# Context keys and values of the last cross-attention made in an early stage and kept in DRAM; expert results gathered inside that attention

### What is the reference?

```python
# layer 0, experts: every token goes to 2 of 8 experts, each with a capacity of 1024
topv, topi = jax.lax.top_k(softmax(xt @ wg), 2)
disp = disp.at[topi, pos_c].add(xk)              # scatter of the tokens to expert slots
y = einsum('ech,ehm->ecm', relu(einsum('ecm,emh->ech', disp, w1) + b1), w2) + b2
out = sum(gate[..., None] * y[topi, pos_c], axis=1)
# layer 2, experts: every token goes to 1 of 8
out = max_prob * (silu(a) * g @ w2[chosen])      # x = x + out
# layer 3, attention; x is the context (the kernel's input), latents the tokens
xn = layernorm(x, ln_x_g, ln_x_b)
ln = layernorm(latents, ln_l_g, ln_l_b)
q = ln @ Wq.T
kv = concatenate([xn @ Wkv.T, ln @ Wlkv.T], axis=1)
k, v = kv[..., :INNER], kv[..., INNER:]          # 2 heads of 64
attn = einsum('bhid,bhjd->bhij', rmsnorm(q) * SCALE, rmsnorm(k))
out = softmax(where(full_mask, attn, -max)) @ v  # then @ Wo.T + bo
```

### What does the change do?

The context's statistics, keys and values are made in layer 0's expert phase, between the scatters: GpSimd computes the power of the statistics after scatter 15, and the eight powers of the groups after scatters 20, 25, ..., 55. The context's load moves to the small loads at the start. Keys and values (1232 KB each) are written to DRAM ahead of layer 0's first slot loads, and read back into SBUF behind the first two slot loads of layer 2's expert loop. Phase 6 is gone. Layer 3's attention gathers the expert results itself, two sequences a step, three steps ahead, and adds them to `X` ahead of its layernorm statistics; the mask is also made there. Some buffers move.

```diff
-        PH3C, PH3X = 6, 7
-        kc = raw[:, 0:NB * S2]
-        vc = raw[0:S2, 2560:2560 + NB * D].rearrange("p (b d) -> p b d", d=D)
-        ctxn = work[0:S2, 0:NB * DC].rearrange("p (b c) -> p b c", c=DC)
-        maskb = raw[:, 6656:6656 + NB * S2]
+        PH3X = 6
+        kc_made = raw[:, 4096:4096 + NB * S2]
+        vc_made = raw[0:S2, 0:NB * D].rearrange("p (b d) -> p b d", d=D)
+        kc = work[:, 0:NB * S2]
+        vc = xall[0:S2, 0:NB * D].rearrange("p (b d) -> p b d", d=D)
+        kc_kept = nc.dram_tensor("kc_kept", (P, NB * S2), F32, kind="Internal").ap()
+        vc_kept = nc.dram_tensor("vc_kept", (S2, NB, D), F32, kind="Internal").ap()
+        ctxn = work[0:S2, 2560:2560 + NB * DC].rearrange("p (b c) -> p b c", c=DC)
+        maskb = raw[:, 3328:3328 + NB * S2]
         wkv, wl, wo3 = l3w[0:DC, 384:640], l3w[:, 0:384], l3w[:, 640:768]
-        s3c = stage[6 % 2]
-
-        stats_c = w2[0:S2, :, :, :].rearrange("p a c d -> p (a c d)")
+        s3c = stage[0]
...
         def context_stats_dve(dve, s):
-            dve.wait_ge(loads.ctxn, 32)
+            dve.wait_ge(loads.ctxn, 16)
...
-            pool.tensor_tensor(rsc, vec, mhalf[0:S2, 0:NB], ALU.pow)
+            pool.tensor_tensor(rsc, vec, mhalf[0:S2, 0:NB], ALU.pow).then_inc(s.c_rs, 1)
...
         def ctx3_pe(pe):
             s = s3c
-            phase_start(pe, PH3C)
+            pe.wait_ge(const.ctx_go, 1)
...
-            phase_end(pe)
+            pe.wait_ge(s.qk, NG)
+            pe.wait_ge(s.v_sb, 2 * NG)
+            pe.wait_ge(s.kt_sb, NG + 1)
+            pe.sem_inc(const.ctx_done, 1)
...
         def ctx3_act(act):
             s = s3c
-            phase_start(act, PH3C)
+            act.wait_ge(const.ctx_go, 1)
...
-        def ctx3_pool(pool):
+            act.sem_inc(const.ctx_done, 1)
+
+        def ctx3_pow(pool, n):
             s = s3c
-            phase_start(pool, PH3C)
-            clear_last_phase(pool, PH3C)
-            for n in range(NG):
-                gather2(pool, n)
-                pool.wait_ge(s.sr, n + 1)
-                pool.tensor_tensor(sr2[0:S2, :], sr[0:S2, :], mhalf[0:S2, 0:8], ALU.pow).then_inc(s.sr2, 1)
-            phase_end(pool)
+            pool.wait_ge(s.sr, n + 1)
+            pool.tensor_tensor(sr2[0:S2, :], sr[0:S2, :], mhalf[0:S2, 0:8], ALU.pow).then_inc(s.sr2, 1)
 
         def ctx3_dve(dve):
             s = s3c
-            phase_start(dve, PH3C)
+            dve.wait_ge(const.ctx_go, 1)
+            context_stats_dve(dve, s)
             dve.wait_ge(loads.l3, 16 * 9)
+            dve.wait_ge(s.c_rs, 1)
             dve.tensor_tensor(l3g[:, 5:6], l3g[:, 4:5], l3g[:, 6:7], ALU.mult)
...
-            dve.tensor_scalar(maskb, mask8[:, :], -1.0, FLT_MAX, ALU.add, ALU.mult)
-            back2_dve(dve)
-            phase_end(dve)
-
-
-
-
-
-
-        s3 = stage[7 % 2]
+            dve.sem_inc(const.ctx_done, 1)
...
+            def gather(m, u):
+
+                at_least(pool, s.first_added, 2 * (m - 1))
+                pool.tensor_copy(slot_now[:, u, :], slot_out[:, ds(m * g3, g3)]).then_inc(s.slots_now, 1)
+                hold(pool, s.slots_now, m + 1)
+                for k in range(g3):
+                    pool.indirect_dma_start(arrived3[:, u, k, :], None, slots_y,
+                                            bass.IndirectOffsetOnAxis(ap=slot_now[:, u, k:k + 1], axis=0))\
+                        .then_inc(loads.gathered[2 + u], 16)
+
+            gather(0, 0)
+            gather(1, 1)
             for h in range(2):
                 other = slice((1 - h) * HD, (2 - h) * HD)
                 pool.memset(qT3[h][other, :], 0.0).then_inc(s.zeroed, 1)
                 pool.wait_ge(s.zeroed, h + 1)
             rstds(0, 0)
+            gather(2, 0)
+            pool.wait_ge(loads.kv3, 16 * 4)
...
-            steps(pool, step, N3 + 1, 4, 3)
+                if within(n, 0, N3 - 3):
+                    gather(n + 3, 1 - u)
+
+            steps(pool, step, N3 + 1, 4, 5)
...
+            dve.wait_ge(loads.ctxn, 32)
+            dve.tensor_scalar(maskb, mask8[:, :], -1.0, FLT_MAX, ALU.add, ALU.mult).then_inc(s.mask, 1)
+            hold(dve, s.mask, 1)
+
             def stats(n, u):
 
+                dve.wait_ge(loads.gathered[2 + u], 16 * (n - u) + 32)
+                for i in range(g3):
+                    x = tile(n * g3 + i)
+                    dve.scalar_tensor_tensor(out=x, in0=arrived3[:, u, i, :], scalar=gtop[:, 0, ds(n * g3 + i, 1)],
+                                             in1=x, op0=ALU.mult, op1=ALU.add).then_inc(s.first_added, 1)
+                hold(dve, s.first_added, (n + 1) * g3)
                 ln_stats(dve, s, n, u, g3)
...
+            if f.layer == 0:
+                pool.sem_inc(const.ctx_go, 1)
             front_pool(pool, f)
...
                     c = k * NB + b
                     pool.indirect_dma_start(slots_x, bass.IndirectOffsetOnAxis(ap=slot_in[:, c:c + 1], axis=0),
                                             tokens[:, b, :], None).then_inc(loads.scattered, 16)
+                    if f.layer == 0 and c == 15:
+                        context_stats_pool(pool, s3c)
+                    if f.layer == 0 and c >= 20 and c % 5 == 0 and c < 60:
+                        ctx3_pow(pool, (c - 20) // 5)
 
...
-        def back2_dve(dve):
-
-            for q in range(4):
-                before = 16 * NB if q < 2 else 0
-                dve.wait_ge(loads.gathered[q], before + 16 * 8)
-                for b in range(q * 8, q * 8 + 8):
-                    dve.scalar_tensor_tensor(out=X[:, b, :], in0=tokens[:, b, :], scalar=gtop[:, 0, b:b + 1],
-                                             in1=X[:, b, :], op0=ALU.mult, op1=ALU.add)
...
             weights(1, 1)
+            sp.wait_ge(s3c.kt_sb, NG + 1)
+            sp.dma_start(kc_kept, kc_made).then_inc(loads.kv3, 16)
+            sp.wait_ge(s3c.v_sb, 2 * NG)
+            sp.dma_start(vc_kept, vc_made).then_inc(loads.kv3, 16)
+            sp.sem_inc(const.ctx_done, 1)
             sp.wait_ge(loads.scattered, 16 * f.scatters)
             load(0, 0)
             load(1, 1)
...
             attn_fold_pe(pe, attn[1])
+            pe.wait_ge(s.gate_step, SLOTTED[0])
+            ctx3_pe(pe)
...
             attn_fold_act(act, attn[1])
+            ctx3_act(act)
...
             all_stored(pool, f, N0 // 2, N0 // 2)
+            pool.wait_ge(loads.kv3, 16 * 2)
+            pool.wait_ge(const.ctx_done, 4)
+            pool.sem_clear(range(s3c.bn.num, s3c.x.num + 1))
             phase_end(pool)
 
         def sorted0_dve(dve, f):
             s = f.s
             sorted_front_dve(dve, f)
+            dve.wait_ge(s.xall, NG)
+            ctx3_dve(dve)
...
             load(0, 0)
             load(1, 1)
+            sp.wait_ge(loads.kv3, 16 * 2)
+            sp.dma_start(kc, kc_kept).then_inc(loads.kv3, 16)
+            sp.dma_start(vc, vc_kept).then_inc(loads.kv3, 16)
...
-            context_stats_pool(pool, f.s)
...
-            context_stats_dve(dve, s)
...
+            sp.dma_start(ctxn, t["ctx"].rearrange("b s c -> s b c")).then_inc(loads.ctxn, 16)
...
-            sp.dma_start(ctxn, t["ctx"].rearrange("b s c -> s b c")).then_inc(loads.ctxn, 16)
+            sp.wait_ge(loads.ctxn, 16)
             sp.dma_start(mask8[:, :], t["mask"].partition_broadcast(P)).then_inc(loads.ctxn, 16)
...
             sorted2_pool(pool, ffn[2])
-            ctx3_pool(pool)
             attn3_pool(pool)
...
```

More of the change, by code:

```diff
@@ L141, in __init__ @@
         self.out0, self.out1 = self.sq, self.ss
-        self.c_bn, self.c_mv, self.c_ve = self.m1, self.m2, self.m3
+        self.c_bn, self.c_mv, self.c_ve, self.c_rs = self.m1, self.m2, self.m3, self.m4
         self.slots_now = self.q_sb
@@ L173, in __init__ @@
         self.out = sem("out")
+        self.kv3 = sem("kv3")
         self.scattered = sem("scattered")
@@ L189, in __init__ @@
         self.slots = sem("slots")
+        self.ctx_go = sem("ctx_go")
+        self.ctx_done = sem("ctx_done")
 def build(nc, t, out):
@@ L201, in build @@
         raw = sb("raw", [P, 10752])
-        work = sb("work", [P, 5600])
+        work = sb("work", [P, 2560 + NB * DC])
         score = sb("score", [P, 2, 10 * P])
@@ L846, in attn2_dve @@
             phase_end(dve)
-        PH3C, PH3X = 6, 7
-        kc = raw[:, 0:NB * S2]
-        vc = raw[0:S2, 2560:2560 + NB * D].rearrange("p (b d) -> p b d", d=D)
-        ctxn = work[0:S2, 0:NB * DC].rearrange("p (b c) -> p b c", c=DC)
-        maskb = raw[:, 6656:6656 + NB * S2]
+        PH3X = 6
[7 more added lines that the diff above has]
+        maskb = raw[:, 3328:3328 + NB * S2]
         wkv, wl, wo3 = l3w[0:DC, 384:640], l3w[:, 0:384], l3w[:, 640:768]
-        s3c = stage[6 % 2]
-        stats_c = w2[0:S2, :, :, :].rearrange("p a c d -> p (a c d)")
+        s3c = stage[0]
+        stats_c = work[0:S2, 1024:1568]
         bnc = stats_c[:, 0:NB * 6].rearrange("p (b k) -> p b k", k=6)
@@ L931, in step @@
                     act.wait_ge(s.kt_ps, n - 1)
```

(45 more changed lines are left out.)

### What did one profiled run look like?

How to read it: one execution, slowest core, us unless ns; L and a number is a source line. 1 busy time by engine, 2 the same in 40 slices (tenths; PEclk the granted TensorE clock), 3 DMA queues, 4 the chain that set the end, 5 groups by cost and what they waited for, 6 DMA issues and landing times.

```text
span 1675.1 us, 26636 instructions
## 1 busy us (share of the span) xinstructions
PE 1320.1 (79%) x7807; PEld 1054.9 (63%) x7808; DVE 909.1 (54%) x2540; ACT 687.5 (41%) x1565; POOL 390.8 (23%) x545
## 2 busy tenths in 40 slices
PE   7999770089979999999879997750899746777688
PEld 6999660057779999999756665550566424556446
DVE  3888770000047777777754665762233345777643
ACT  4766530034436666666423433420333223444331
POOL 1111116700033333332110001127100462222210
PEclk9999955589989999999957997955899657787679
DMA  8000101123210000000220000011111110000001
GB/s 223 33 0 0 38 1 45 52 79 107 82 29 14 13 13 13 13 13 10 82 77 3 9 6 1 4 42 48 34 41 41 32 29 1 1 0 0 0 13 38
DMA packets 56146, 53.51 MB, mean 32 GB/s; under 512 B 12619, under 2 KB 46459, under 8 KB 55355
## 3 DMA queue, kind: packets, MB, share of 16 engines
q1 hardware_dynamic: 49947, 40.22, 7.9%
q0 software_dynamic: 6144, 12.60, 2.4%
HBM read 33.45 MB, written 19.33 MB: 32 GB/s over the span
## 4 chain that ended last, share of the span: by engine, by line
PE 64%; POOL 10%; issue 10%; DVE 10%; ACT 2%; DVEq 1%; DMA 1%; POOLq 1%; SPq 0%; ACTq 0%
PE bank L371 12%; PE bank L479 6%; PE bank L494 6%; POOL slots_x L1620 5%; PE bank L1443 4%; PE bank L1899 4%; PE bank L1790 3%; PE bank L1800 3%; PE bank L1451 3%; PE bank L520 3%; PE bank L506 3%; PE bank L1917 2%; PE bank L1300 2%; POOL sb_xall L1633 2%; DVE sb_X L2032 1%
## 5 line engine op out<-in xcount | busy, mean ns | idle before, releaser
L371 PE MATMUL bank<-sb_ctxT,sb_fold 96*128 (+1 forms) x1536 | 252.1, 300 | 9.2 <-POOLq L281 8.5
L371 PEld LDWEIGHTS bank<-sb_ctxT,sb_fold 96*128 96x128 f32 x1536 | 218.8, 195 | 10.2 <-POOLq L281 8.7
L479 PE MATMUL bank<-sb_work 128*128 128x128 f32 x960 | 136.1, 278 | 2.0 <-issue 1.8
L313 POOL TENSOR_TENSOR sb_ve<-sb_mv,sb_epss 128x1 f32<-128x1 f32 (+1 forms) x104 | 20.6, 198 | 471.3 <-DVE sb_mv L308 471.3
L479 PEld LDWEIGHTS bank<-sb_work 128*128 128x128 f32 x960 | 120.0, 191 | 4.7 <-issue 2.1
L575 ACT COPY sb_work<-bank 128x256 f32<-128x256 f32 (+1 forms) x160 | 78.1, 488 | 106.5 <-PE bank L506 103.6
L1848 DVE TENSOR_TENSOR sb_silu<-bank,sb_work 128x512 f32<-128x512 f32 x16 | 11.1, 692 | 198.8 <-PE bank L1800 198.8
L1451 PEld LDWEIGHTS bank<-sb_w,sb_hid 128*128 128x128 f32 x704 | 88.7, 192 | 40.2 <-issue 26.2
L1443 PE MATMUL bank<-sb_xall,sb_w 128*128 (+1 forms) x224 | 110.2, 611 | 2.2 <-DVE sb_X L2005 1.3
L1620 POOL DMA_INDIRECT slots_x<-sb_xall,sb_work x96 | 92.3, 961 | 83.1 <-DVE sb_work L1702 29.0
L2032 DVE SCALAR_TENSOR_TENSOR sb_X<-bank,sb_gates,sb_X 128x128 f32 (+1 forms) x256 | 82.4, 349 | 43.6 <-PE bank L1451 28.7
(11 more groups left out here) (248 smaller groups left out, 2814.9 us busy)
## 6 DMA issues: line engine op xcount, KB each, us to landing
slots_x<-sb_w SPq DMA_DIRECT2D x4, 1024.0 KB, 14.8
sb_w<-in_L_w SPq DMA_DIRECT2D x16, 256.0 KB, 3.0
sb_score<-slots_x SPq DMA_DIRECT2D x16, 256.0 KB, 2.8
slots_y<-sb_silu SPq DMA_DIRECT2D x16, 256.0 KB, 2.3
sb_raw<-in_L_w SPq DMA_DIRECT2D x1, 4096.0 KB, 13.2
sb_score<-slots_x SPq DMA_DIRECT2D x39, 64.0 KB, 1.8
slots_y<-sb_silu SPq DMA_DIRECT2D x39, 64.0 KB, 1.6
sb_fold<-in_L_w SPq DMA_DIRECT2D x1, 2048.0 KB, 18.2
```

The lines of the kernel that those rows point to most:

```text
L371: ins = pe.matmul(dst[:, 2 * i * S2:2 * (i + 1) * S2], fold_w[:, (h + i) * P:(h + i + 1) * P], ctxT[:, ds(first_seq * S2, 2 * S2)], start= ...
L479: ins = pe.matmul(bank[7][:, 0:D], probsT[:, i * P:(i + 1) * P], vals[:, i * P:(i + 1) * P], start=(i == 0), stop=(i == a.wide // P - 1))
```

### How fast was the old version?

| engine | busy us | share of the span |
|---|---|---|
| TensorE matmul (PE) | 1320.1 | 79% |
| VectorE (DVE) | 909.1 | 54% |
| ScalarE (ACT) | 687.5 | 41% |
| GpSimd (POOL) | 390.8 | 23% |

### What was predicted before the run?

GpSimd was taken to pace both places changed, layer 0's scatters and phase 6. The terms summed as 59 - 21 - 2 - 4 - 3 = 29 us gained, from 1671.4 to 1642 us, range 1631 to 1655 us.

### Faster or slower?

Run time went down by 1.6%.

The changed kernel takes 1648.22 us (median of four runs, 1644.78 to 1649.62) against 1673.25 us for the kernel before in the same comparison (four runs as well), 25.0 us less. The two medians divide to 0.985; the ratio given with its 95% interval is 0.9838 (0.9821 to 0.9855), and this interval holds both figures and lies clear of 1.

A forecast was written before the change was run, and what follows sets the result against it.

The forecast's parts named there:

- 59 gained: Phase 6, ahead of layer 3's attention: of its 68.9 us some 59 us leave the path, about 10 us stay.
- 21 for the powers and the first wait: Layer 0's scatters: GpSimd's powers delay the last scatter by 13.4 us plus 5.46 us, the first group's wait adds about 2.
- 2 for the stores: Layer 0: the two stores, issued shortly before the last scatter, may hold up the first slot loads by about 2 us.
- 4 for the keys and values read back: Layer 2: the 2.5 MB read back stand in the queue ahead of the third slot load, allowed 4 us.
- 3 in the attention: Layer 3's attention: gathers fit GpSimd's idle time, adding fits VectorE's waits for the power; 3 us allowed over 16 steps.
- The three small allowances: Losses allowed for stores in layer 0 (2 us), read back in layer 2 (4 us) and attention steps (3 us).
- the rival: Layer 0: context's chain in series with scatters, each power waits a full 6.65 us chain; about 1680 us, slower given 0.02.

### Why was the prediction nearly right?

**The main cause.** Making the context's keys and values among layer 0's scatters and gathering inside the attention together empties the stretch between layer 2's experts and the attention: from the drain after the experts to the attention's first projection it fell from 73.7 to 14.2 us, a gain of 59.5 us. A little over half of it, 32.3 us, comes back, 21.1 of them because the scatters stretch was not idle for the engine that had to take the powers. GpSimd issued a scatter every 1.26 us there while the other engines stood still, and nine powers (5.46 us and eight of 1.67 us) put the last scatter from 335.5 to 356.6 us. With the powers replaced by copies the last scatter went out at 337.6 us and the kernel took 1627.98 us, 20.2 us less than the changed kernel.

**The sum.** It was forecast as 59 gained, less 21 for the powers and the first wait, 2 for the stores, 4 for the keys and values read back and 3 in the attention, so 29 us. The traces show 59.5, less 21.1, 3.9, 1.9, 4.9 and, to the end of the program, 0.4, so 27.3 us; the medians differ by 25.0 us (1673.25 to 1648.22). The gain and the powers came out as worked out, at 59.5 for 59 and 21.1 for 21. The three small allowances each missed by about 2 us, two of them low and one high, so that they come to 10.7 us instead of 9: that the sum is this close is partly luck.

**The powers, and the rival.** The prediction held that only the first group would wait for its chain, about 2 us, and later groups hide behind five scatters. The first power waited 1.91 us and none after it did. The rival, scatters and chain in series for about 1680 us, did not come about: five scatters take 6.3 us, and even with the powers reduced to 0.2 us copies each group after the first followed its scatters without a wait. The 6.65 us at which the rival priced a group's chain was the old phase's period with four gathers in it; with the gathers taken out of that phase a group took 5.5 us, less than five scatters.

**Neither part pays alone.** The prediction did not ask how the 59 us split, and took GpSimd to pace the old phase with the others waiting for it. But GpSimd's 32 gathers (40.0 us by themselves) and the context's chain of 5.5 us a group ran side by side there at 6.6 us a group, so removing one left the other. With the context moved and all gathers ahead of the attention, the stretch from drain to projection lost 21.8 us and the kernel took 1678.64 us, a ratio of 1.0024 to the kernel before (1.0010 to 1.0038), since the powers, the stores and the read back had put the drain after the experts 24.7 us later (1311.02 to 1335.67 us). With the gathers moved and the context left in its phase it lost 9.7 us, the attention grew by 5.6, and the kernel took 1671.42 us, 0.9977 (0.9968 to 0.9987). The two parts add up to -21.8 - 9.7 = -31.5 us in that stretch; together they take 59.5.

**The stores.** Allowed for 2 us, as a hold on layer 0's first slot loads; from layer 0's last scatter to layer 2's last are 3.9 us more. The place was another one: the first slot load took 2.67 us against 2.72, so it was not held up. Instead the landing of the last scatter took 5.12 us against 2.22, 2.9 us more, with 2.5 MB of stores issued 7 us ahead of it; the remaining 1.0 us is not accounted for. All four kernels with the stores show 5.1 to 5.2 us, the kernel before and the one with the context left late 2.2 us; that is the comparison of whole kernels, no run moved the stores alone. The Trainium skill, page "DMA: Bandwidth & Descriptors", section "Queues, rings and completion order", says that each DMA engine takes turns between the queue rows that have work. The trace agrees: from 349 to 357 us the stores' queue moved 2.02 MB and the scatters' queue 0.23 MB beside it, and the scatter issued at 349.06 us landed 5.2 us later, while the stores still ran to about 360 us.

**The read back.** Allowed for 4 us, and 1.9 us measured. The third slot load of layer 2, 64 KB, landed 10.37 us after its issue behind the two loads of 1232 KB, where the median of such loads is 1.8 us. By the same section of the Trainium skill each engine consumes the descriptors of one ring in order; the trace agrees with its 10.37 us. TensorE waited only 1.38 us for it, because its first two tiles took 3.78 us each of up-projection at a granted clock of 0.50 (1.2 GHz), after 53.3 us without matmuls; at 0.99 such a tile takes 1.98 us. The same slow start stood in the kernel before, with 3.79 and 3.78 us, and hid most of the load.

**The attention: the step that missed.** The prediction laid the adding into VectorE's waits for the power, 0.7 us a step, and the gathers into GpSimd's idle time, and allowed 3 us in all; 4.9 us were lost, 4.8 of them in the 15 intervals between the first power and the last. The gathers did fit: in 100 us of the attention GpSimd still waited 49.6 us for VectorE, against 78.0 us in the kernel before. The wait for the power is gone from the trace, so the adding, 0.6 us a step, did use it up, and VectorE then reaches the scaling of queries and keys by its own work instead. With the adding left out the wait came back and 15 intervals took 174.5 us, against 176.8 with it and 172.0 in the kernel before. That gives back 2.3 of the 4.8 us, no more than the spread of the three kernels with both gathers and adding inside, 175.1 to 177.6 us.

What the prediction left out shows in TensorE's row. Its idle time in the 15 intervals is 48.6 us in the kernel before and 48.7 in the changed one; the busy time of the same matmuls grew from 123.4 to 128.1 us, 4.7 of the 4.8 us, at a granted clock of 0.78 instead of 0.80, so with more of the stretch at the lower of the two levels (1.2 and 2.4 GHz). The kernels with gathers inside have 125.3 to 130.2 us of it at 0.78 to 0.79, the two without 122.4 and 123.4 at 0.81 and 0.80. So the loss stands in matmuls that took longer beside a lower clock, and not in longer waits of TensorE. Whether the gathers, the adding or the changed rhythm of the steps cost it the clock is not settled.

### What carries over to other kernels?

Before filling a stretch in which engines stand idle, look at which engine sets its length: the matmuls and vector work that moved there cost no more than the first group's wait of 1.9 us, the 18.8 us of powers on the pacing engine cost all of their time. Where two chains run side by side in a phase, price the removal of each by what the other leaves; here each alone moved the time by less than half a per cent, one of them the wrong way, and both together took 1.5 to 1.6% off it. A bulk transfer issued just ahead of a transfer that something waits for belongs into the sum, at the price that the wait has there and not at its own length.

### What did the hardware show that was not expected?

GpSimd's power grows with the columns, not with the partitions: 0.70 us for 128x2, 1.64 us for 128x8, 1.67 us for 77x8 and 5.46 us for 77x32, about 0.16 us a column, while a copy took 0.19 us at 77x8 and 0.21 us at 77x32. A load that lands 8.6 us late (10.37 against 1.8 us) delayed TensorE by 1.38 us only, since two tiles of matmuls at 1.2 GHz, 3.78 us each, filled the time. And a gather whose index is copied by GpSimd itself starts 0.8 us after that copy, in the attention eight times in 100 us (6.5 us in total). There GpSimd has idle time for it; ahead of the attention's first gather the 0.8 us stand on the chain that ended last (1342.25 to 1343.05 us).
